# Reordered first loads and first bank, and the experts' sum shared between VectorE and GpSimd, in a recurrent decoder layer on eight cores

## What was changed

The first key weights are the second transfer in SyncE's queue and no longer follow the vectors in ScalarE's; the unmixed channels of the first sequence are third. The first bank begins with the mixed channels and ends with the unmixed ones; all other banks keep their order. VectorE makes the first difference before it prepares the mix constants.

In the sum of the experts VectorE takes experts 0 to 5 of the first 128 tokens; its partial sums lie in the upper halves of two PSUM banks. GpSimd multiplies experts 6 and 7 by their factors in one operation and adds the two; VectorE adds its result. ScalarE scales all eight identity matrices, of which GpSimd had scaled three.

The orders of all engines in between are changed, and some products of the second scan and of the reciprocals' refinement are moved between VectorE and GpSimd (`ON_VECTOR`). The diff, cut to the core: the reordered lists are shown for the beginning of GpSimd's and ScalarE's, and left out for the rest.

```diff
-        odd = mixed[:, 1, 0, 0:C]
+        odd_sum = mixed[:, 1, 0, 0:C]
...
+        even, odd = decay_bank[:, C:2 * C], scan_bank[:, C:2 * C]
...
             "check": ((0, 1),),
-            "estimate": ((0, 1), (3, 0), (3, 1)),
-            "in": ((2, 0), (2, 1), (3, 1)),
-            "value": ((0, 1), (1, 1), (2, 0), (2, 1), (3, 0), (3, 1)),
-            "timed": ((0, 0), (2, 0), (2, 1), (3, 0), (3, 1)),
-            "boost": ((0, 1), (3, 1)),
+            "estimate": ((0, 1),),
+            "in": ((0, 1), (2, 0), (2, 1), (3, 1)),
+            "value": ((1, 1), (2, 0), (2, 1), (3, 0), (3, 1)),
+            "timed": ((0, 1), (1, 1), (2, 1), (3, 0), (3, 1)),
+            "boost": ((0, 1), (1, 0), (1, 1), (2, 1), (3, 1)),
...
-            for i in (0, 2):
-                sync.dma_start(x_in(0, i), x_turned[0, :, i * T:(i + 1) * T]).then_inc(in_x[0][i], 16)
+            sync.dma_start(x_in(0, 0), x_turned[0, :, 0:T]).then_inc(in_x[0][0], 16)
+            load_w(0, 0)
+            sync.dma_start(x_in(0, 2), x_turned[0, :, 2 * T:3 * T]).then_inc(in_x[0][2], 16)
...
             part(1)
             check(0, 0)
+            estimate(0, 0)
             mix(1, 0)
-            estimate(0, 0)
             newton(0, 0)
             mix(1, 2)
             part(2)
**Rows 1.** -445,51 +445,50 @@
             mix(2, 0)
             mix(2, 2)
             mix(2, 1)
+            check(1, 0)
+            scale_and_shift(0)
             part(3)
-            scale_and_shift(0)
-            check(1, 0)
             estimate(1, 0)
-            mix(3, 0)
+            newton(1, 0)
             check(1, 1)
             estimate(1, 1)
-            newton(1, 0)
             cross_in(0, 0)
             cross_value(0, 0)
-            cross_in(0, 1)
+            cross_value(0, 1)
+            cross_timed(0, 0)
+            mix(3, 0)
             cross_boost(0, 0)
             cross_residual(0, 0)
-            cross_timed(0, 1)
             scale_and_shift(1)
             cross_residual(0, 1)
             mix(3, 2)
             mix(3, 1)
             check(2, 0)
             cross_in(1, 0)
+            estimate(2, 0)
             cross_in(1, 1)
-            estimate(2, 0)
             own_scale_and_shift()
-            cross_value(1, 0)
             newton(2, 0)
             estimate(2, 1)
+            cross_value(1, 0)
+            cross_timed(1, 0)
             check(2, 1)
-            cross_timed(1, 0)
-            cross_boost(1, 0)
             cross_residual(1, 0)
             check(3, 0)
-            cross_timed(1, 1)
             scale_and_shift(2)
-            cross_boost(1, 1)
             cross_residual(1, 1)
...
             pool.wait_ge(wmean_step, 1)
-            for e in POOL_DIAGONALS:
-                pool.tensor_scalar(diagonal[:, e, :], ident[:, :], factor[:, 1, e:e + 1], None, ALU.mult)\
-                    .then_inc(pool_diagonal, 1)
+            pool.wait_ge(y_kept, E)
+
+            pool.tensor_tensor(gated[:, :, :], er[:, 1, :, 0:C],
+                               factor[:, 0, E - 2:E].rearrange("p (e o) -> p e o", o=1).broadcast_to([P, 2, C]),
+                               ALU.mult).then_inc(pool_shares, 1)
+            pool.wait_ge(pool_shares, 1)
+            pool.tensor_tensor(hidden[:, 0, :], gated[:, 0, :], gated[:, 1, :], ALU.add).then_inc(pool_shares, 1)
...
-            act.dma_start(wk[:, 0, 0, :, :], w_kvr[0, 0].rearrange("p (k n) -> p k n", k=JT)).then_inc(in_w[0][0], 16)
...
+            exp_k(0, 1)
             scale_shifted(1, 0)
-            exp_k(0, 1)
             scale_shifted(1, 2)
+            exp_r(0, 1)
             refine(0, 0)
-            exp_r(0, 1)
+            seed(0)
...
-            keep_shared()
 
             act.wait_ge(wmean_step, 1)
             for e in range(E):
-                if e not in POOL_DIAGONALS:
-                    A.activation(diagonal[:, e, :], ident[:, :], ACT.Copy, scale=factor[:, 1, e:e + 1])\
-                        .then_inc(diagonal_done, 1)
+                A.activation(diagonal[:, e, :], ident[:, :], ACT.Copy, scale=factor[:, 1, e:e + 1])\
+                    .then_inc(diagonal_done, 1)
...
+                first = (b, m, j) == (0, *PROJECTIONS[0])
                 if b == 0:
                     pe.wait_ge(in_w[m][j], 16)
-                if (m, j) == PROJECTIONS[0]:
-                    pe.wait_ge(in_x[b][2], 16)
                 before = proj_count(b, m, j) - 1 - K_BANKS
                 if before >= 0:
 
                     mm, jj = PROJECTIONS[before % len(PROJECTIONS)]
                     pe.wait_ge((ek_done, ekv_done, er_done)[mm], at(before // len(PROJECTIONS), jj))
                 bank = proj_bank(b, m, j)
-                pe.matmul(bank[:, :], wk[:, m, j, 1, :], x_in(b, 2), start=True, stop=False)
-                pe.wait_ge(*mixed_at(b, m))
-                pe.matmul(bank[:, :], wk[:, m, j, 0, :], mixed[:, b % PARITY, m, :], start=False, stop=True)\
-                    .then_inc(projected, 1)
+                for k in (0, 1) if first else (1, 0):
+                    if k == 0:
+                        pe.wait_ge(*mixed_at(b, m))
+                    elif (m, j) == PROJECTIONS[0]:
+                        pe.wait_ge(in_x[b][2], 16)
+                    last = pe.matmul(bank[:, :], wk[:, m, j, k, :], mixed[:, b % PARITY, m, :] if k == 0 else x_in(b, 2),
+                                     start=(k == 0) == first, stop=(k == 1) == first)
+                last.then_inc(projected, 1)
...
-                for i, e in enumerate(ROW_ORDER):
-                    if e in POOL_DIAGONALS:
-                        pe.wait_ge(pool_diagonal, POOL_DIAGONALS.index(e) + 1)
-                    else:
-                        pe.wait_ge(diagonal_done, e + 1)
+                for e in range(E):
+                    pe.wait_ge(diagonal_done, e + 1)
                     last = pe.matmul(wo_banks[1][:, 0:C], diagonal[:, e, :], y_tile(e, 1), start=False,
-                                     stop=i == E - 1, skip_group_check=True)
+                                     stop=e == E - 1, skip_group_check=True)
...
-                V.tensor_tensor(total[:, :, :], kvr_banks[2][:, :].rearrange("p (t c) -> p t c", t=OT),
-                                x2_rows[:, :, :], ALU.add).then_inc(combined, 1)
+                V.tensor_tensor(even, kvr_banks[2][:, 0:C], x2_rows[:, 0, :], ALU.add)
+                V.tensor_tensor(total[:, 1, :], kvr_banks[2][:, C:2 * C], x2_rows[:, 1, :], ALU.add).then_inc(combined, 1)
...
-                for e in range(E):
-                    if e == 1:
-                        V.tensor_scalar(odd[:, :], y_tile(e, 0), factor[:, 0, e:e + 1], None, ALU.mult).then_inc(odd_done, 1)
-                    elif e % 2:
-                        dve.wait_ge(odd_done, e // 2)
-                        V.scalar_tensor_tensor(odd[:, :], y_tile(e, 0), factor[:, 0, e:e + 1], odd[:, :],
-                                               ALU.mult, ALU.add).then_inc(odd_done, 1)
-                    else:
-                        dve.wait_ge(combined, 1 + e // 2)
-                        V.scalar_tensor_tensor(total[:, 0, :], y_tile(e, 0), factor[:, 0, e:e + 1], total[:, 0, :],
-                                               ALU.mult, ALU.add).then_inc(combined, 1)
-                dve.wait_ge(odd_done, E // 2)
+
+                V.scalar_tensor_tensor(even, y_tile(0, 0), factor[:, 0, 0:1], even, ALU.mult, ALU.add)\
+                    .then_inc(combined, 1)
+                V.tensor_scalar(odd, y_tile(1, 0), factor[:, 0, 1:2], None, ALU.mult).then_inc(odd_done, 1)
+                for e in range(2, E - 2):
+                    sums, done, before = (odd, odd_done, e // 2) if e % 2 else (even, combined, 1 + e // 2)
+                    dve.wait_ge(done, before)
+                    V.scalar_tensor_tensor(odd_sum[:, :] if e == E - 3 else sums, y_tile(e, 0), factor[:, 0, e:e + 1], sums,
+                                           ALU.mult, ALU.add)\
+                        .then_inc(done, 1)
+                dve.wait_ge(pool_shares, 2)
+                dve.wait_ge(combined, E // 2)
+                V.tensor_tensor(even, even, hidden[:, 0, :], ALU.add).then_inc(combined, 1)
+                dve.wait_ge(odd_done, E // 2 - 1)
                 dve.wait_ge(combined, 1 + E // 2)
-                V.tensor_tensor(total[:, 0, :], total[:, 0, :], odd[:, :], ALU.add).then_inc(combined, 1)
-
-
-            final_rows = (total[:, 0, :], wo_banks[1][:, 0:C])
+                V.tensor_tensor(even, even, odd_sum[:, :], ALU.add).then_inc(combined, 1)
+
+            final_rows = (even, wo_banks[1][:, 0:C])
...
-            dve.wait_ge(in_vec, 16)
-            V.tensor_scalar(minus_mix[:, :], vec[:, 4:4 + KVR, 0], -1.0, None, ALU.add).then_inc(first_apart, 1)
-            V.tensor_scalar(other_mix[:, :], vec[:, 4:4 + KVR, 0], -1.0, 1.0, ALU.mult, ALU.add).then_inc(mix_ready, 1)
             dve.wait_ge(edges, 2)
             dve.wait_ge(in_x[0][0], 16)
```

(182 more changed lines are left out.)

## What the kernel has to compute

```python
# x, ctx: (4, 512, 256)
xx = q_shift_1d(x)                      # channels 0..63 from t-1, 64..127 from t+1, rest as they are
xk, xv, xr = [x * m + xx * (1 - m) for m in (mix_k, mix_v, mix_r)]
k, v, r = xk @ Wk.T, xv @ Wv.T, xr @ Wr.T
# scan over t: out = (a + e^(u+k) v) / (b + e^(u+k)); a = a e^w + e^k v; b = b e^w + e^k
x = layernorm(x + (sigmoid(r) * scan(w / T, u / T, k, v)) @ Wo.T)
# scan over t with x as keys and ctx as values:
#   out = A + exp(u + k) * (v * B + max(t - 1, 0))
#   A = exp(-w) A + [t > 0] exp(k) v;  B = exp(w) B + [t > 0] exp(-k)
x = layernorm(x + cross(x, ctx, w, u))
# 8 experts, top 2 of sigmoid scores; each expert's weight is its MEAN over the tokens that chose it
for e in range(8):
    y = (silu(x @ gate[e].T) * (x @ up[e].T)) @ down[e].T
    out += where(chosen[:, e], y * wmean[e], 0)
x = layernorm(x + out + shared_mlp(x))
```

## Where the time went without the edit

| | |
|---|---|
| median of 3 runs | 121.86 us |
| profiled execution | 121.76 us |
| its span on the slowest core | 120.0 us (cores: 119.1 to 120.0) |
| busy TensorE | 108.1 us, 90% |
| busy VectorE | 106.2 us, 89% |
| busy ScalarE | 88.8 us, 74% |
| busy GpSimd | 80.8 us, 67% |
| granted TensorE clock | 0.990 to 0.999 on the eight cores |

### Its profile

One profiled execution on the slowest core, in us unless ns is written; L12 is line 12 of the kernel. 1 busy time (PEld: TensorE's weight loads), 2 busy tenths in 40 slices (PEclk: granted clock), 3 DMA queues, 4 the chain that ended last, 5 costly groups with the idle time before them and its releaser, 6 DMA issues.

```text
span 120.0 us, 1864 instructions; the slowest of 8 cores (119.1 to 120.0 us)
## 1 busy us (share of the span) xinstructions
PE 108.1 (90%) x526; PEld 72.1 (60%) x526; DVE 106.2 (89%) x192; ACT 88.8 (74%) x229; POOL 80.8 (67%) x94
## 2 busy tenths in 40 slices
PE   6999999999996999789999989999989989599940
PEld 6944444754462844433558767788866777488720
DVE  1477999959999999999999998998999999999981
ACT  4103849999999699999999999969996753644500
POOL 7201697697969589979999599429885847232830
PEclk9999999999999999999999999999999999999999
DMA  3998999999995532000000140000000000000002
GB/s 67 226 245 265 262 334 305 337 326 300 320 333 195 175 79 98 0 0 0 0 0 5 25 150 3 0 0 0 5 0 3 0 0 0 0 5 0 0 0 87
DMA packets 5289, 12.45 MB, mean 104 GB/s; under 512 B 1184, under 2 KB 2464, under 8 KB 4896
## 3 DMA queue, kind: packets, MB, share of 16 engines
q1 hardware_dynamic: 4992, 12.21, 33.7%
q10 hardware_dynamic: 288, 0.14, 0.5%
HBM read 12.08 MB, written 0.26 MB: 103 GB/s over the span
## 4 chain that ended last, share of the span: by engine, by line
DVE 41%; PE 19%; ACT 17%; issue 11%; POOL 5%; DMA 4%; POOLq 1%; DVEq 0%; ACTq 0%
DVE bank L1148 11%; PE bank L892 7%; PE bank L874 5%; ACT x L596 5%; DMA wk<-w_kvr 4%; PE bank L876 4%; ACT x L584 4%; DVE ekv L1183 3%; DVE ekv L1166 3%; POOL rstd L376 3%; ACT x L605 2%; DVE bank L1177 2%; DVE xsb L1148 2%; DVE ekv L1214 2%; DVE xek L1257 2%
## 5 line engine op out<-in xcount | busy, mean ns | idle before, releaser
L874 PE MATMUL bank<-x,wk 128*128 128x512 f32 x48 | 25.1, 603 | 0.1
L876 PE MATMUL bank<-mixed,wk 128*128 128x512 f32 x48 | 24.5, 592 | 0.0
L979 PE MATMUL bank<-x_turned,gu 128*128 128x256 f32 x80 | 18.9, 382 | 1.2 <-DVE gated L1272 1.2
L979 PEld LDWEIGHTS bank<-x_turned,gu 128*128 128x128 f32 x80 | 14.9, 191 | 3.5 <-DVE gated L1272 1.7
L892 PE MATMUL bank<-wo,ekv 128*128 128x256 f32 x64 | 15.1, 386 | 1.4 <-ACT bank L643 1.2
L876 PEld LDWEIGHTS bank<-mixed,wk 128*128 128x128 f32 x48 | 9.1, 189 | 11.6 <-issue 10.6
L892 PEld LDWEIGHTS bank<-wo,ekv 128*128 128x128 f32 x64 | 11.7, 189 | 5.7 <-ACT bank L643 3.1
L874 PEld LDWEIGHTS bank<-x,wk 128*128 128x128 f32 x48 | 8.8, 194 | 9.0 <-issue 7.7
L420 POOL TENSOR_TENSOR hidden<-gated,half_up 128x256 f32<-128x256 f32 x10 | 6.8, 686 | 7.3 <-DVE gated L1272 4.2
L1148 DVE TENSOR_TENSOR_SCAN bank<-bank,ek 128x512 f32<-128x512 f32 x8 | 9.8, 1227 | 1.6 <-ACT ek L536 1.2
L353 POOL TENSOR_TENSOR mixed<-mixed,x 128x512 f32<-128x512 f32 x9 | 10.0, 1125 | 1.9 <-ACT mixed L556 1.9
(11 more groups left out here) (155 smaller groups left out, 257.2 us busy)
## 6 DMA issues: line engine op xcount, KB each, us to landing
x<-x_turned SPq DMA_DIRECT2D x11, 256.0 KB, 8.0
gu<-gate_up SPq DMA_DIRECT2D x1, 2560.0 KB, 15.5
rows<-x_rows SPq DMA_DIRECT2D x4, 512.0 KB, 7.5
ctx<-ctx_turned SPq DMA_DIRECT2D x4, 512.0 KB, 6.9
dn<-down SPq DMA_DIRECT2D x1, 1280.0 KB, 18.3
wk<-w_kvr SPq DMA_DIRECT2D x5, 128.0 KB, 5.9
wo<-w_o SPq DMA_DIRECT2D x1, 256.0 KB, 6.8
out<-total SPq DMA_DIRECT2D x2, 128.0 KB, 1.7
```

Of the source, the lines that this page charges most:

```text
L874: pe.matmul(bank[:, :], wk[:, m, j, 1, :], x_in(b, 2), start=True, stop=False)
L876: pe.matmul(bank[:, :], wk[:, m, j, 0, :], mixed[:, b % PARITY, m, :], start=False, stop=True)\
L979: last = pe.matmul(kvr_banks[u % 2][:, g * OWN:(g + 1) * OWN], gu[:, k, u, g, :], x2_turned[:, k, :], start=g == 0 and k == 0, stop=k == J ...
```

## Expected

The prediction let the first projection and the end of the experts' sum carry the gain, with dense VectorE and TensorE work between: 121.86 - 1.0 (head) - 0.5 (tail) + 0.1 (middle) is about 120.5 us, range 119.4 to 121.5.

## Measured

Change in run time: -0.65%.

| | before | after |
|---|---|---|
| median of 13 runs each | 121.97 us | 121.08 us |
| ratio of the times | | 0.9935, 95% interval 0.9919 to 0.9951 |
| profiled execution | 121.76 us | 121.72 us |
| its slowest core | core 2, 120.0 us | core 5, 119.9 us |
| the other seven cores | 119.1 to 119.9 us | 118.7 to 119.2 us |

The change makes the kernel 0.65% faster, 0.8 us; 121.08 us lies in the range. Disturbed executions, in which cores are granted a lower TensorE clock, are left out of every ratio and of every comparison of single timings. So core 2 is compared here, 120.0 us before and 119.2 after.

A forecast was written before the change was run, and what follows sets the result against it.

The forecast's parts named there:

- the head: First projection: weights second in SyncE's queue and mixed channels first bring ScalarE's read forward; 1.0 us booked as gain.
- the tail: End of the experts' sum: VectorE's 3.86 us falls to 3.34 with GpSimd's shares beside it; 0.5 us booked as gain.
- the new orders between them: Middle: a reordering, products moved between VectorE and GpSimd, where GpSimd takes 1.1 to 1.3 us; 0.1 us given back.
- the sum for the new chain: Head: landing about 3.8, differences 1.40, constants about 0.2, first mix 0.69, both matmul halves 1.72; ends about 7.9 us.
- the baseline of 8.86: Head before: key weights land about 6.5 us, 1.72 us of matmuls follow, and ScalarE reads the bank at 8.86.
- The landing of the first channels: Head: put at about 3.8 us; if they land near 4.8, the head's gain is only 0.1 us.
- What the head gains passes through: Dense middle, VectorE at 89% and TensorE at 90% of the span: the head's gain should largely reach the end.
- the landing of the second sequence's channels: Middle: GpSimd waited for it until 11.59 us; it does not move, and the head's gain could be lost in it.
- VectorE's sum: Tail: nine operations of 3.86 us become six accumulates at about 0.41 and two adds of 0.44 each, 3.34 us.
- the second half's rows on TensorE: Tail: after ScalarE's identities end near 113.6 us, these rows still end before 115.66, where they are read.
- the price of a product on VectorE: Middle: VectorE takes 0.7 us for a product where GpSimd takes 1.1 to 1.3 us.
- The way to the other side: Last two sequences: VectorE waits once in each for a GpSimd product, 1.3 us each; about 124.0 us, head's gain lost.

The follow-up runs named there:

- the kernel with ScalarE's pair moved: Kernel before, with the logarithm and inverse of the third sequence's first tile moved behind the second sequence's row sums and squares on ScalarE: 122.29 us against 122.31, ratio 1.001.
- the one without the shift: Kernel before with the new head, its two differences replaced by one zero-writing operation on 128 partitions: median 127.97 us, with four to eight cores at a lower clock in each execution.

## Afterwards

### Why the prediction's range held while its sources were wrong

The measured gain is 0.8 us (ratio 0.9935, 0.9919 to 0.9951), where 1.4 us had been forecast: 1.0 from the head (weights loaded second, unmixed channels third, first bank begun with the mixed channels), 0.5 from the tail (the experts' sum shared with GpSimd, partial sums in PSUM), and 0.1 given back by the new orders between them. The range held the time by luck in part: an overestimate of 1.0 us in one place was half met by an underestimate of 0.5 in another. The main cause of the measured outcome is two things of about the same size: the tail (the part alone: ratio 0.9964, 0.9944 to 0.9984, 0.44 us) and the new orders (alone: 0.9965, 0.9948 to 0.9983, 0.43 us). The head adds nothing that can be measured: with the head put back as it was and all else changed, the ratio was 0.9929 (0.9907 to 0.9950).

**The head, forecast 1.0 us, measured none within about 0.3 us.** The step that failed is the sum for the new chain (first channels land, differences, constants, first mix, both halves of the matmuls, at 7.9 us ScalarE reads the bank), and with it the baseline of 8.86. The terms given add up to 7.8.

- The landing of the first channels was put at 3.8 us; its median over the cores was 3.80. The weights landed at a median of 4.29 instead of 6.10 us. That part was right.
- From that landing to the end of the first mix it took 2.5 us (median 6.30), where 2.3 had been booked.
- From the end of the mix to ScalarE's first read it took about 2.3 us, where 1.72 had been booked for two halves of matmuls. The wait for the mix, the weight load ahead of the first matmul and the step to ScalarE were left out, and the first of the four passes took 0.45 to 0.51 us on five cores and 0.73 to 0.83 on three, where the others take 0.43. So the read came at a median of 8.58 us and not at 7.9; why that first pass is longer was not tried.
- The forecast set its 7.9 against 8.86, the slowest core's read before. Over the eight cores the read had come at 7.25 to 8.86, median 8.48, since landings differ by 1 to 2 us from core to core. Slowest against slowest it is 8.86 and 8.88. Both figures move from execution to execution: in five further profiled executions with the old head the slowest core read at 9.14 to 9.51 us, and in one with the new head alone at 9.07. So the new head may still save the slowest core a little, which the times don't show.
- Under it lies a trade that the sum did not see. Before, the half with the unmixed channels ran while VectorE made the mix, and only one half stood behind the mix. Now both do. And the unmixed channels, third in the queue, landed at 6.71 instead of 5.77 us, so that the old order in the bank waits for them: with the new loads and the old order in the bank TensorE began on every core 0.13 to 0.14 us after they landed, and the first read came at a median of 8.96 us. With the new loads and the new order it was 8.73, and 8.58 in the whole change. So the order in the bank pays back a part of what the loads cost; how large a part is open, as the same head gave medians of 8.29 to 8.70 us in other executions.
- That the differences and the first mix bound the new head was shown by halving the time of the differences (0.70 instead of 1.40 us, the shift of the first sequence left out): the first mix ended 1.7 instead of 2.5 us after the landing, and the read came at a median of 8.27 us instead of the 8.73 with the new head alone.

**What the head gains passes through.** As far as the cores of the kernel before show it, this premise held, but there was no gain to pass through. From the first scan to the factors seven of the eight cores needed 101.20 to 101.33 us, although they began up to 1.0 us apart. There is a limit, and it is the one that the forecast named, the landing of the second sequence's channels: the eighth core, which began at 7.96 us, took 102.0, and its chain of waits runs over that landing, at 11.81 us, and GpSimd's product behind it.

**The tail, forecast 0.5 us, measured 0.48 in the trace.** VectorE's sum was booked at 3.34 us and took 3.31; GpSimd's two shares at 1.8 us took 1.84; ScalarE's eight identities took 2.45. The forecast said that the second half's rows on TensorE would still end in time. They end at 114.79, 4.45 us after the factors (the eight row products take 111.10 to 114.79, 3.7 us in all), and the last statistics, at 114.83, now wait for them. So not all of the 0.55 us by which VectorE's sum is shorter arrives. With 4.83 us before and 4.49 now from the factors to these statistics, 0.34 us of the 0.48 come there. The other 0.14 come behind them: GpSimd's last power takes 0.56 instead of 0.70 us, while VectorE's norm beside it reads PSUM and no longer SBUF; this was not tried by itself, and no term of the forecast stood for it. So the size of the tail came out right partly by luck.

**Between them, 0.1 us to give back, measured 0.4 us gained.** The step that failed is the price of a product on VectorE, 0.7 us wherever it stands. One final product of the second sequence took 1.62 us before, beside a GpSimd product that had begun 0.03 us earlier, and 0.67 us after. Exchanging two products in GpSimd's list (its final product of the second sequence and its first mix of the fourth), in the kernel before and with nothing else, shortened it to 1.09 us and brought the factors from 101.27 to 100.70 us after the first scan. The time of that kernel rests on one execution, 121.69 us beside a median of 122.08; the 0.5 us in the trace is there on all eight cores. So how the two engines' products meet is enough to explain the worth of the new orders. It is not shown that it is all of it: on core 2 the orders alone are 1.4 us ahead at a scan of the third sequence's second tile (51.45 - 9.52 against 52.91 - 9.56) and lose 0.9 of it again by the factors.

The product took 1.62, 1.09 and 0.67 us as GpSimd's began 0.03, 0.56 and 0.96 us before it; in all three VectorE's product ended 1.63 to 1.65 us after GpSimd's had begun. The Trainium skill, SBUF — State Buffer, "Who interferes with whom", states that VectorE and GpSimd share a pair of SBUF ports under an exclusive lock, and that a VectorE instruction with two SBUF inputs contends with a GpSimd instruction that reads SBUF. The same page of the Trainium skill, "Summary: rules for kernel authors", states that in this case the second one to issue is fully blocked until the first finishes. The traces agree with both.

In the tail, with the partial sums in PSUM, VectorE's six products follow each other at 0.39 us (110.55 to 112.90) beside GpSimd's. Before, one with two SBUF inputs took 0.58 us, and the eight followed each other at 0.43 us (111.03 to 114.45). The Trainium skill, SBUF — State Buffer, "Who interferes with whom", says that a VectorE instruction with at most one SBUF input, outside the two-port modes, does not contend. The tail is in keeping with that, but no run shows it by itself, since GpSimd's work beside the sum changed too.

**The way to the other side,** GpSimd products that make VectorE wait in the last two sequences for 1.3 us each, did not come about; from the third sequence's row sums to the factors the orders alone need 44.4 us on core 2 (100.79 - 56.41), and before it was 44.3 (101.27 - 57.00).

### What to carry to other kernels

Where two operands of a sum in one bank arrive at different times, put the later one last, and count what must then run behind it: moving a load forward gains nothing if the work that had hidden under the old wait now stands behind the new one. Compare medians over the cores, or the slowest with the slowest, when the start depends on loads. And when VectorE and GpSimd both work from SBUF, look for products that take longer than their siblings and see what the other engine began just before; another place in one list can be worth as much as taking an operation away.

### What the runs showed of the hardware that was not expected

- GpSimd and VectorE block each other over SBUF until the instruction that began first has ended, and the wait is inside the record of the blocked one: 1.62 instead of 0.67 to 0.69 us on VectorE, 1.54 instead of 1.09 us on GpSimd. Such a wait appears in no idle time. One sign gives it away: whether VectorE's product began 0.03, 0.56 or 0.96 us after GpSimd's, it ended about 1.64 us after GpSimd's had begun.
- One late landing may cost more than its delay. In the profiled execution after, core 5 waited for the first rows until 17.64 us, which on the other cores landed by 17.22. It reached the factors 102.31 us after its first scan, the others after 100.80 to 101.02. It was the slowest core, 119.9 us beside 118.7 to 119.2. Its chain of waits has the landing, and behind it a final product on VectorE that took 1.61 us in place of 0.69, GpSimd's having begun 0.04 us before it. Two other cores that fell behind had the same product at 1.5 us: 102.38 us from the first scan to the factors in the kernel with ScalarE's pair moved, 102.82 in the one without the shift. That the landing is what shifts the two engines against each other was not tried by itself. From the chain of waits of core 5:

```profile
8.22 9.41 DMA rows<-x_rows
...
17.66 1.12 ACT bank L645 x2
...
20.91 0.69 DVE ekv L1199
...
21.70 1.61 DVE ekv L1215
```
